# Linear attention plus a mixture of experts: the routed down projection in plain fp32, with tokens on the output partitions

## The edit

Each down product h @ Wd was three fp32r matmuls with the weights stationary and 512 tokens moving, its result transposed and so turned back by TensorE. Now hT itself, in fp32, is stationary (128 tokens at a time) and the rows of Wd (128 columns) are moving: 32 fp32 matmuls per expert, whose results have tokens on the partitions. The splits of h and Wd into high and low parts, the copy of the result to SBUF and the transposition back are gone. The down weights are loaded on a semaphore of their own, one step later, because the loaded tile itself is now read by the matmuls.

```diff
 # ScalarE
-                def high(k):
-                    wait(act, s_h, b * 2 * IC + k + 1)
-                    wait(act, s_eops, b * 2 - 1 + k // IC)
-                    act.activation(hTh[:, k % IC, k // IC * HALF:(k // IC + 1) * HALF], hraw[:, k % 2], ACT.Copy).then_inc(s_hhi, 1)
...
-                            act.activation(wdh[:, par], wd_s[:, par], ACT.Copy).then_inc(s_whi, 1)
...
-                        act.activation(eoT[:, h], psX[h][:, :], ACT.Copy).then_inc(s_eoT, 1)
 # VectorE
-                        dve.tensor_tensor(wdl[:, par], wd_s[:, par], wdh[:, par].bitcast(F32), ALU.subtract).then_inc(s_wlo, 1)
...
-                    dve.tensor_tensor(hTl[:, k % IC, part], hraw[:, k % 2], hTh[:, k % IC, part].bitcast(F32),
-                                      ALU.subtract).then_inc(s_hlo, 1)
...
-                        dve.tensor_tensor(hraw[:, k % 2], gg[:, k % 2], psUU[k % 2][:, :], ALU.mult).then_inc(s_h, 1)
+                        wait(dve, s_eops, b * 2 - 1 + k // IC)
+                        dve.tensor_tensor(hT[:, k % IC, part], gg[:, k % 2], psUU[k % 2][:, :], ALU.mult).then_inc(s_h, 1)
...
-                        wait(dve, s_backps, b * 2 + h + 1)
+                        wait(dve, s_eops, b * 2 + h + 1)
 # TensorE
-            def turn_back(b, h):
-                wait(pe, s_eoT, b * 2 + h + 1)
-                for a in range(HT):
-                    last = pe.transpose(psX[h][:, a * P:(a + 1) * P], eoT[:, h, a * P:(a + 1) * P], ident)
-                last.then_inc(s_backps, 1)
...
-                        wait(pe, s_hlo, b * 2 * IC + (h + 1) * IC)
+                        pe.wait_ge(s_wd[q], landed(b, q))
+                        wait(pe, s_h, b * 2 * IC + (h + 1) * IC)
                         wait(pe, s_eo, b * 2 - 1 + h)
-                        part = slice(h * HALF, (h + 1) * HALF)
-                        for m in range(IC):
-                            last = product(psX[h][:, :], (wdh[:, q, m, :], wdl[:, q, m, :]), (hTh[:, m, part], hTl[:, m, part]),
-                                           m == 0, m == IC - 1)
+                        for a in range(HT):
+                            chunk = slice((h * HT + a) * P, (h * HT + a + 1) * P)
+                            for m in range(IC):
+                                last = pe.matmul(psX[h][:, a * D:(a + 1) * D], hT[:, m, chunk], wd_s[:, q, m, :],
+                                                 start=(m == 0), stop=(m == IC - 1))
                         last.then_inc(s_eops, 1)
 # SyncE
+            def down_weights(e, par):
+                wait(sp, s_eops, (e - 1) * 2)
+                sp.dma_start(wd_s[:, par], wd[bass.ds(e, 1)].rearrange("o p c d -> p (o c) d")).then_inc(s_wd[par], 16)
```

More of the change, by code:

```diff
@@ L46 @@
 LN_EPS = 1e-5
-WEIGHTS_AT = (0, 4, 6)
+WEIGHTS_AT = (0, 4)
 LAG = 2
@@ L240, in program @@
         so = at([P, 2, TPB, D])
-        gg, hraw = at([P, 2, HALF]), at([P, 2, HALF])
-        eoT = at([P, 2, HALF])
+        gg = at([P, 2, HALF])
+        at([P, 2, 2, HALF])
         eo = at([P, 2, ST, D])
@@ L252, in program @@
         late = []
-        for at, n in ((picking(ST * WIN), 2), (work(), 4), (picking(2 * ST * WIN), 2)):
+        for at, n in ((picking(ST * WIN), 2), (work(3072), 1), (work(), 2), (picking(2 * ST * WIN), 2)):
             late += [at([P, FT, D]) for _ in range(n)]
+        late.insert(3, sb("late_more", [P, FT, D])[:, :, :])
         at = work()
@@ L262, in program @@
         brow_s = X1T
-        hTh, hTl = sb("hTh", [P, IC, CAP], F32R), sb("hTl", [P, IC, CAP], F32R)
+        hT = sb("hT", [P, IC, CAP])
         wguh, wgul = sb("wguh", [P, 2, 2, I], F32R), sb("wgul", [P, 2, 2, I], F32R)
-        wdh, wdl = sb("wdh", [P, 2, IC, D], F32R), sb("wdl", [P, 2, IC, D], F32R)
         xgTh, xgTl = sb("xgTh", [P, CAP], F32R), sb("xgTl", [P, CAP], F32R)
@@ L310, in program @@
         s_filled, s_late = [sem(f"s_filled{n}") for n in range(2)], sem("s_late")
[L311 to L314, removed]
+        s_wd = [sem(f"s_wd{n}") for n in range(2)]
+        s_trps, s_xhi, s_xlo, s_whi, s_wlo = (sem(n) for n in ("s_trps", "s_xhi", "s_xlo", "s_whi", "s_wlo"))
+        s_ggps, s_uups, s_gg, s_h, s_eops, s_eo = (sem(n) for n in ("s_ggps", "s_uups", "s_gg", "s_h", "s_eops", "s_eo"))
         s_fin = [sem(f"s_fin{n}") for n in range(FG)]
@@ L348, in weights @@
             def weights(e, par):
-                wait(sp, s_wlo, (e - 1) * 3)
+                wait(sp, s_wlo, (e - 1) * 2)
                 sp.dma_start(wgu_s[:, par], wgu[bass.ds(e, 1)].rearrange("o p g i -> p (o g) i")).then_inc(s_wt[par], 16)
-                sp.dma_start(wd_s[:, par], wd[bass.ds(e, 1)].rearrange("o p c d -> p (o c) d")).then_inc(s_wt[par], 16)
+            def down_weights(e, par):
+                wait(sp, s_eops, (e - 1) * 2)
+                sp.dma_start(wd_s[:, par], wd[bass.ds(e, 1)].rearrange("o p c d -> p (o c) d")).then_inc(s_wd[par], 16)
             for par in range(2):
@@ L359, in _ @@
                 weights(e, e)
+                down_weights(e, e)
             sp.wait_ge(s_soft, 2 * SOFT)
@@ L397, in late_load @@
                 if g == 2:
-                    sp.wait_ge(s_wlo, 3 * E)
+                    sp.wait_ge(s_wlo, 2 * E)
                 if g == 6:
@@ L401, in late_load @@
                 sp.dma_start(late[g], acc_tok[3][:, g * FT:(g + 1) * FT, :]).then_inc(s_late, 16)
-            sweep(sp, weights, 0, first=2, stop=12)
-            weights(12, 0)
+            weights(2, 0)
+            for e in range(3, 13):
+                weights(e, e % 2)
+                down_weights(e - 1, 1 - e % 2)
             for g in range(2):
@@ L407, in _ @@
             weights(13, 1)
+            down_weights(12, 0)
             for g in range(2, NG):
@@ L410, in _ @@
             weights(14, 0)
+            down_weights(13, 1)
             for g in range(NSTAGE):
@@ L413, in _ @@
             weights(15, 1)
+            down_weights(14, 0)
             for g in range(NSTAGE, 5):
                 more_load(g)
+            down_weights(15, 1)
             for g in range(2):
@@ L628, in routed @@
                         act.activation(gg[:, k % 2], psGG[k % 2][:, :], ACT.Gelu).then_inc(s_gg, 1)
-                        if k:
-                            high(k - 1)
                     if live(c) and k in WEIGHTS_AT:
                         n = WEIGHTS_AT.index(k)
-                        act.wait_ge(s_wt[par], landed(c, par, 2))
+                        act.wait_ge(s_wt[par], landed(c, par))
                         wait(act, s_eops, (c - 1) * 2)
-                        if n < 2:
-                            act.activation(wguh[:, par, n, :], wgu_s[:, par, n, :], ACT.Copy).then_inc(s_whi, 1)
-                        else:
-                            act.activation(wdh[:, par], wd_s[:, par], ACT.Copy).then_inc(s_whi, 1)
[L640 to L645, removed]
-                        act.activation(eoT[:, h], psX[h][:, :], ACT.Copy).then_inc(s_eoT, 1)
-                    if live(c):
+                        act.activation(wguh[:, par, n, :], wgu_s[:, par, n, :], ACT.Copy).then_inc(s_whi, 1)
+                if live(c):
+                    for h in range(2):
                         wait(act, s_trps, c * 2 + h + 1)
@@ L903, in weights_low @@
                 def weights_low(n):
[L904 to L908, removed]
-                        dve.tensor_tensor(wdl[:, par], wd_s[:, par], wdh[:, par].bitcast(F32), ALU.subtract).then_inc(s_wlo, 1)
-                def low(k):
-                    part = slice(k // IC * HALF, (k // IC + 1) * HALF)
-                    wait(dve, s_hhi, b * 2 * IC + k + 1)
-                    dve.tensor_tensor(hTl[:, k % IC, part], hraw[:, k % 2], hTh[:, k % IC, part].bitcast(F32),
-                                      ALU.subtract).then_inc(s_hlo, 1)
+                    wait(dve, s_whi, c * 2 + n + 1)
+                    dve.tensor_tensor(wgul[:, par, n, :], wgu_s[:, par, n, :], wguh[:, par, n, :].bitcast(F32),
+                                      ALU.subtract).then_inc(s_wlo, 1)
                 if live(i):
@@ L921, in routed @@
                     if live(b):
+                        part = slice(k // IC * HALF, (k // IC + 1) * HALF)
                         wait(dve, s_gg, b * 2 * IC + k + 1)
                         wait(dve, s_uups, b * 2 * IC + k + 1)
-                        wait(dve, s_hlo, b * 2 * IC + k - 1)
-                        dve.tensor_tensor(hraw[:, k % 2], gg[:, k % 2], psUU[k % 2][:, :], ALU.mult).then_inc(s_h, 1)
-                        if k:
-                            low(k - 1)
+                        wait(dve, s_eops, b * 2 - 1 + k // IC)
+                        dve.tensor_tensor(hT[:, k % IC, part], gg[:, k % 2], psUU[k % 2][:, :], ALU.mult).then_inc(s_h, 1)
                         if k in ADDS.get(b, {}):
@@ L931, in routed @@
                         weights_low(0)
-                if live(b):
-                    low(2 * IC - 1)
                 if live(i):
```

(3 more changed lines are left out.)

## What the kernel has to compute

```python
scores = softmax(flat_x @ gate_w.T).T              # 16 x 8192
topk_weight, topk_idx = top_k(scores, C)           # C = 1024
xg = flat_x[topk_idx]
g = einsum('ecd,eid->eci', xg, Wg)                 # d = 128, i = 512
u = einsum('ecd,eid->eci', xg, Wu)
h = gelu(g) * u
eo = einsum('eci,edi->ecd', h, Wd)                 # the down projection
eo = eo * topk_weight[..., None]
flat_out = zeros_like(flat_x).at[topk_idx.reshape(-1)].add(eo.reshape(-1, d))
```

## The kernel as it stood

| what | before |
| --- | --- |
| median of 3 runs | 701.59 us |
| the profiled execution, its own time | 697.66 us |
| its span in the trace | 695.9 us |
| TensorE matmul busy | 555.7 us (80%), 2952 instructions |
| VectorE busy | 560.4 us (81%), 1308 instructions |
| ScalarE busy | 358.0 us (51%), 653 instructions |
| GpSimd busy | 413.9 us (59%), 394 instructions |
| chain that ended last, GpSimd | 37% of the span |
| chain that ended last, TensorE | 26% |
| chain that ended last, VectorE | 17% |
| chain that ended last, issue | 14% |

### Its profile

One profiled execution on the slowest core, in us unless ns is written; L12 is line 12 of the kernel. 1 busy time (PEld: TensorE's weight loads), 2 busy tenths in 40 slices (PEclk: granted clock), 3 DMA queues, 4 the chain that ended last, 5 costly groups with the idle time before them and its releaser, 6 DMA issues.

```text
span 695.9 us, 10370 instructions
## 1 busy us (share of the span) xinstructions
PE 555.7 (80%) x2952; PEld 428.7 (62%) x2952; DVE 560.4 (81%) x1308; ACT 358.0 (51%) x653; POOL 413.9 (59%) x394
## 2 busy tenths in 40 slices
PE   5999999995778787699999999899988989970000
PEld 4788888863445444488887777687766767750000
DVE  3888888886999998678888888778877888874295
ACT  3555555544334333466666666666555666540065
POOL 1323333323445455776777777777777777867374
PEclk9999999996999999989999999999999999995555
DMA  6133333314996544732433334333327846863774
GB/s 205 47 92 90 90 90 90 85 37 114 168 251 193 166 151 152 215 106 86 129 128 120 114 114 128 92 107 121 116 84 263 267 129 178 218 124 27 145 205 151
DMA packets 137947, 93.72 MB, mean 135 GB/s; under 512 B 23858, under 2 KB 126386, under 8 KB 137908
## 3 DMA queue, kind: packets, MB, share of 16 engines
q1 hardware_dynamic: 125456, 70.10, 36.0%
q0 software_dynamic: 12160, 23.09, 12.7%
q10 hardware_dynamic: 292, 0.07, 0.0%
HBM read 54.43 MB, written 38.80 MB: 134 GB/s over the span
## 4 chain that ended last, share of the span: by engine, by line
POOL 37%; PE 26%; DVE 17%; issue 14%; DMA 3%; ACT 2%; ACTq 0%; DVEq 0%; POOLq 0%
POOL picking L500 16%; POOL rows L513 16%; DVE picking L814 6%; POOL rows L516 5%; PE bank L1056 5%; PE bank L1098 2%; PE wide L1104 2%; PE bank L1113 2%; DVE work L1019 2%; PE bank L1069 2%; DMA rows<-work,idx 2%; PE bank L1071 2%; PE wide L1092 2%; DVE X L1015 1%; PE bank L1084 1%
## 5 line engine op out<-in xcount | busy, mean ns | idle before, releaser
L500 POOL DMA_INDIRECT picking<-rows,idx x128 | 131.3, 1026 | 38.9 <-issue 38.9
L513 POOL DMA_INDIRECT rows<-work,idx x104 | 109.0, 1048 | 35.1 <-issue 31.4
L1224 PE MATMUL bank<-xgTh,wguh 128*128 128x512 f32 x256 | 104.1, 407 | 9.0 <-DVE work L925 9.0
L1226 PE MATMUL bank<-xgTh,wgul 128*128 128x512 f32 x256 | 100.8, 394 | 0.0
L1225 PE MATMUL bank<-xgTl,wguh 128*128 128x512 f32 x256 | 100.5, 393 | 0.0
L925 DVE TENSOR_TENSOR work<-work,bank 128x512 f32<-128x512 f32 x128 | 87.7, 685 | 14.1 <-PE bank L1226 1.5
L628 ACT ACTIVATE work<-bank 128x512 f32<-128x512 f32 x128 | 76.5, 597 | 43.2 <-PE bank L1226 41.7
L622 ACT ACTIVATE hTh<-work 128x512 fp32r<-128x512 f32 x128 | 80.2, 627 | 19.2 <-DVE work L925 19.2
L915 DVE TENSOR_TENSOR hTl<-work,hTh 128x512 fp32r<-128x512 f32 x128 | 87.8, 686 | 1.5
L476 POOL TENSOR_TENSOR work<-work 128x512 f32<-128x512 f32 x30 | 40.9, 1366 | 42.9 <-ACT work L602 42.8
L1224 PEld LDWEIGHTS bank<-xgTh,wguh 128*128 128x128 f32 x256 | 48.6, 190 | 28.5 <-ACT work L628 14.5
(11 more groups left out here) (182 smaller groups left out, 1254.8 us busy)
## 6 DMA issues: line engine op xcount, KB each, us to landing
rows<-zeros SPq DMA_DIRECT2D x24, 512.0 KB, 4.9
work<-rows SPq DMA_DIRECT2D x17, 512.0 KB, 4.0
rows<-work SPq DMA_DIRECT2D x32, 256.0 KB, 2.4
work<-in_wgu SPq DMA_DIRECT2D x16, 512.0 KB, 3.5
work<-in_xT SPq DMA_DIRECT2D x16, 256.0 KB, 2.9
work<-in_x SPq DMA_DIRECT2D x16, 256.0 KB, 3.1
work<-in_wd SPq DMA_DIRECT2D x16, 256.0 KB, 3.9
rows<-X SPq DMA_DIRECT2D x8, 512.0 KB, 5.0
```

Source lines behind the costliest of these rows:

```text
L500: pool.indirect_dma_start(out=xg[:, e % NXG, a, 0:last - first], out_offset=None, in_=rows[acc_of(e) // 2 if carries(e) else 0], in_offset ...
L513: pool.indirect_dma_start(out=table, out_offset=where, in_=eo[:, e % 2, a, :], in_offset=None, element_offset=at).then_inc(s_scat[acc_of(e ...
L1224: pe.matmul(ps, lhs[0], rhs[0], start=first, stop=False)
L1226: return pe.matmul(ps, lhs[1], rhs[0], start=False, stop=last)
```

## Forecast, written ahead of the run

The prediction took GpSimd, never resting in the routed stage, as the bound, with TensorE just under it. From 701.6 us it took 13 us for faster issues and 2 us for an earlier first scatter: 687 us, range 680 to 697.

## Measured

About level: a run takes 0.47% less time than it did.

The kernel after took 699.37 us (median of 20 runs, 695.91 to 702.98) against 702.16 us before (20 runs): a ratio of 0.9953, with a 95% interval of 0.9935 to 0.9971. That is 2.8 us, or half a per cent.

The account below looks back on a forecast made before the run.

Parts of the forecast that it names:

- 13 us by faster issues on GpSimd: Routed experts: with nine of eleven VectorE subtractions per expert gone, 17 us of 21 us excess could go; 13 us taken.
- 2 us by an earlier first scatter: Expert 0: without the copy and transposition back, its first scatter comes sooner, another 2 us of the 3.66.
- VectorE's subtractions slowed GpSimd: Routed experts: VectorE's SBUF-to-SBUF subtractions were read as lengthening GpSimd's issues, by about 0.1 us an issue.
- TensorE's sum: TensorE per expert: down at most 7.5 us, gate and up 10.9, transpositions and slots under 2; near 20, under GpSimd's 20.2.
- the way to 735 us: Down product: 32 fp32 weight loads not hidden behind matmuls, TensorE needing 24 us per expert, kernel near 735 us; slower 0.04.
- the chained scatter-adds: Last three experts: the three chained scatter-adds, like the final layer norm, were to keep their length.

## Looking back

### Why the prediction was wrong: TensorE took over, and the last experts were not left alone

I had forecast 687 us, 15 us less, from 13 us by faster issues on GpSimd and 2 us by an earlier first scatter, with the rest unchanged. The kernel took 699.37 us, 2.8 us less.

**The main cause: GpSimd's issues became faster as forecast, but TensorE's longer down product, with VectorE's order of work around it, kept most of that from reaching the total.** From the first scatter of expert 0 to that of expert 13, GpSimd's 208 issues sum to 203.2 us instead of 216.8, 13.6 us less; of this 6.1 us went into waiting, and by the profiles another 1.6 us were lost in front of this stretch and 4.2 us in the last three experts. In the stretch, TensorE and not GpSimd now sets the pace: GpSimd's 16 issues per expert need 20.3 us, but from expert 5 to 11 the first scatters are 21.05 to 21.09 us apart, and GpSimd waits about 1.1 us in front of each expert for results. When half of the down matmuls were left out and nothing else was touched, these waits vanished and the kernel took 686.92 us, 12.4 us less. By the profiles, which are 11.3 us apart, 3.6 us of that lie in front of the first scatter, 3.0 in the long stretch and 5.0 in the last experts, so the pace is the smallest of the three. Half of the product is also more than the change added to it (16 matmuls take 3.57 us; the product took 5.4 before and 7.14 after).

**That VectorE's subtractions slowed GpSimd was right.** I had read the difference between an issue of 0.95 and one of 1.10 us as the work of VectorE's subtractions with both operands in SBUF. With the eight subtractions of hTl per expert left out of the kernel before, and TensorE's work unchanged, the kernel took 690.4 us, 12.1 us less; so the rest of the change cost about 9 us. In the long stretch GpSimd's issues sum to 7.7 us less there, and the stretch is 7.7 us shorter. In the middle of an expert of the kernel after too, the issues are at 0.95 to 0.99 us. The Trainium skill says of this, in "SBUF — State Buffer", section "Who interferes with whom", that a VectorE instruction with two SBUF inputs contends with a GpSimd instruction that reads SBUF; the runs agree, with 12.1 us for 128 such subtractions.

**The step that failed was TensorE's sum.** I had said that it "stays near 20 us per expert, just under GpSimd's 20.2"; its bounds (7.5, 10.9 and 2) add up to 20.4, so there was no room in it, and measured were 21.05 to 21.09. The down product itself was sized well: at most 7.5 us was forecast, 7.14 measured (5.4 before). The loads of fp32 weights, which I named as the way to 735 us, are hidden behind the matmuls: 32 matmuls with their loads take these 7.14 us, no more than the 7.5 that I had put down without loads that stick out. Missing was a wait: in each expert from 4 to 12 TensorE stands still for about 1.5 us (17.0 us in all 15 such waits) until VectorE's first product frees two PSUM banks, because VectorE first scales the last expert's results. 10.9 for gate and up (48 matmuls at 0.227), 7.1 for down, 1.1 for transpositions and the small matmuls for row numbers, and 1.9 for this wait with the slower matmuls around it (from the first gate matmul to the next down product pass 12.8 us) give the 21 us. The wait was there before (9.0 us), when GpSimd never waited for results between the first scatter and the last three experts. With the scaling put behind the next expert's first products, this wait fell to 1.5 us in all, the distance to 20.7 us, and the kernel took 691.4 us with all its work done, 7.9 us less than after; but only 2.4 us of that came from the long stretch, and most from the last experts.

**The first scatter came later, not sooner.** I had forecast 2 us less, because the copy and the transposition back are gone. From first gather to first scatter it was 35.75 us against 34.19. The removed steps gave nothing: from the end of expert 0's down product to its first scatter pass 2.83 us, and 2.88 before, because VectorE scales these results only after a subtraction for the next expert's rows (xgTl), before as after. The down product, with the transposition between its halves, grew from 5.94 to 7.58 us. With half of its matmuls this stretch was 3.6 us shorter, the time of the 16 matmuls left out.

**The last experts did not keep their length.** I had taken the chained scatter-adds as fixed. From the first of expert 13 to the last issue they took 54.64 us against 50.40. Two things that were in the program before now fall harder on GpSimd's scatter-adds: eight of the 24 took 1.95 to 2.59 us, where in the kernel before five took 1.97 to 2.14, and expert 14's first one waited 4.94 us, where it had waited 3.81. Three of VectorE's additions of tables were under way when a scatter-add of expert 13 began, and these took 2.28 to 2.59 us instead of 1.55; with the additions cut to a few elements they took 1.55 to 1.58 and the kernel 695.8 us. And loads of 512 KB ran while expert 13's scatter-adds landed, which is the wait of 4.94 us; with the loads cut it was 2.39 us and the kernel took 696.7 us. In the kernel before, the same three additions began at 588.3, 592.1 and 595.9 us, while GpSimd was still gathering ahead of expert 13's first scatter-add (598.4), and the issues beside them took 0.94 to 0.99 us. After the change GpSimd scatters right behind VectorE, so the additions for the next expert meet it. That this order of work comes from TensorE's pace is not shown by these two kernels, but two others bear it out. With half of the down matmuls the three additions began at 575.2 to 580.8 us, ahead of expert 13's first scatter-add at 588.2, and the stretch was 49.6 us; with the scaling put later they began at 581.9 to 588.3, ahead of 594.5, and the stretch was 48.3 us.

My 13 us for the issues came out (13.6), but in part by luck: a GpSimd that waits meets fewer of VectorE's operations. With half of the matmuls, where it does not wait, 19 of the 208 issues took over 1.05 us, against 7 in the kernel after, they sum to 206.5 us, and the long stretch became 10.4 us shorter than before, not 13. VectorE's two remaining subtractions (wgul, the low parts of the gate and up weights) still lengthen issues: with VectorE's order changed, one that began while wgul was subtracted took 1.32 us.

### What to carry to other kernels

When a change speeds up the bottleneck and lengthens the next engine's work, add up the second engine's whole cycle, its waits among them: a wait that costs nothing behind a slower engine can become part of the pace once that engine is faster. Here an engine's order of work held back much of the gain, and putting one group of operations later gave more (7.9 us) than the change itself (2.8 us). And a change of pace moves every later meeting of engines: look at what falls beside a serial chain at the end, even if the chain itself is untouched.

### What the runs showed of the hardware

An indirect DMA's issue on GpSimd that begins while VectorE runs an operation with both operands in SBUF, and would otherwise be over sooner, ends a nearly fixed time after that operation, by what is issued. In the last experts of the kernel after the additions ended at 597.27, 600.01 and 602.91 us and the issues at 598.72, 601.44 and 604.34: 1.45, 1.43 and 1.43 us later, where an undisturbed issue takes 1.55 from its own start. Gathers and plain scatters held up by such operations ended 0.80 to 0.88 us after them in the kernels before and after and in those with half of the matmuls, without the subtractions and with the other order. VectorE's products with one operand in PSUM do nothing of the kind: in the kernel after they run through the whole stretch, and 51 of the 52 gathers and plain scatters that began beside one took 0.94 to 1.00 us. The comparison that makes U, which reads only one tile of its size (fp16, in SBUF) and one value per partition, does hold an issue up: one that began 0.09 us after it ended 0.85 us after its end (timeline of VectorE and GpSimd with half of the matmuls):

```profile
386.73 0.48 DVE L882 TENSOR_SCALAR U<-iota,off 128x1024 f16<-128x1024 f16 x1
...
386.82 1.24 POOL L522 DMA_INDIRECT rows<-work,idx  x1 [0.30 <-issue]
```

An issue that begins first is spared: in the kernel before one began at 588.33 us and an addition at 588.35, and the issue took 0.99. (One that began at 592.14, 0.01 us behind the next addition, was spared too, with 0.95.) The addition was not held up by it either: it took 1.24 us, where others took 1.22. Issues and operations can also fall into step: in the middle of an expert of the kernel before, VectorE's subtractions began at 462.88 and 464.30 us and GpSimd's issues at 463.28 and 464.69, both 1.4 us apart, so that each issue met one.

The Trainium skill ("SBUF — State Buffer", section "SBUF: two separate sides") says that of a VectorE operation with two SBUF inputs and a GpSimd operation that reads SBUF the one that starts first holds the shared ports for its whole length. Where VectorE starts first these rows agree; where GpSimd's issue starts first the measurement differs, as the addition took 1.24 us beside an issue of 0.99. In "Who interferes with whom" the same page of the Trainium skill infers that such a tensor_tensor does not hold up the building of DMA descriptors; for indirect DMAs, which read their row numbers from SBUF, the measurement differs: the scatter-adds were held up by 0.73 to 1.04 us.
